# Value products on turned 16-bit planes, with values scaled by a power of two, in a macaron transformer layer

## The chip, the cores and the metric

The kernel runs on 1 core of one Trainium2 chip. The metric is the device time of one execution in microseconds; a time of the kernel is the median of several runs. The profile is one execution, taken by the hardware profiler.

## The reference

The input x is 4 batches of 512 tokens of 256 numbers in f32. The layer has three residual steps, each on a layernorm:

```
x = x + 0.5 * ffn(layernorm(x))
x = x + attention(layernorm(x))
x = x + 0.5 * ffn(layernorm(x))        # the same weights again

ffn(h):   shared = (silu(h @ Wsg) * (h @ Wsu)) @ Wsd            # 256 -> 256 -> 256
          top 2 of 16 experts by softmax(h @ router.T), weights normalised to 1
          routed = sum over the two of weight * (silu(h @ gate[e]) * (h @ up[e])) @ down[e]   # 256 -> 128 -> 256
          ffn = shared + routed
attention(h):  w = codes * repeat(scales, 32 rows)              # q, k, v, o: 256 x 2048, o: 2048 x 256
          q, k, v = h @ wq + bq, h @ wk + bk, h @ wv + bv       # 16 heads of 128
          out = softmax(q @ k.T / sqrt(128)) @ v                # for each batch and head, 512 x 512
          attention = out @ wo + bo
```

All of it is in f32. The kernel keeps that precision by splitting each operand of a product into a high and a low plane and adding three products: high with high, high with low, low with high.

## The kernel before, in words

One program runs each engine's instructions in the order written; engines wait for each other's counters (semaphores, named after the work they count). SP issues most transfers, in order: a wait in SP's program holds every transfer behind it.

The first ffn (0 to some 142 us): tokens are scattered by expert into `xs_dram` in memory, 48 tiles of 128 rows go through the experts (`tiles(0)`), and POOL gathers the results back (`fetch`, L618) into `comb` sums that VectorE adds to `X` (L1412). The second ffn after attention (913 to 1039 us) does the same with `tiles(1)`.

Attention has 64 units, one for a batch and a head. Heads are taken in 4 groups of 4 (NG, HG); unit u is head u % 4 of group u // 16, in batch u // 4 % 4. In the turn of unit u TensorE does the scores of unit u, the projections of q and k of unit u+1, the value products of unit u-1 and the output projection of unit u-2, and a block of v products for a later batch (`v_block`). ScalarE takes exp (L992) and the high plane of the probabilities (`p_a`, L1005); VectorE takes the maxima (L1532), the low plane (`p_b`, L1546) and low planes of q, k and v (`bias_lo` L1525, `v_lo` L1519). The planes of the probabilities are f16, and scaled by P_SCALE.

The probabilities must be turned before the value products. SP sends them through transposing transfers, two in a unit (`flip`, L464 to L471), into `turned[u % 2]`, still f16. POOL then casts each 128x512 block to fp32r into `PT` (`cast`, L682, eight in a unit), and TensorE's value products read `PT` and `V`, both fp32r (`pv`, L1958 to L1965):

```
ph, pl = m.PT[:, 0, kb, :], m.PT[:, 1, kb, :]
nc.tensor.matmul(bank[1][:], vh, ph, start=(kb == 0), stop=False)
nc.tensor.matmul(bank[1][:], vh, pl, start=False, stop=False)
ins = nc.tensor.matmul(bank[1][:], vl, ph, start=False, stop=(kb == QB - 1))
```

`v_hi` on ScalarE (L980) writes the high plane of V from the bank, `v_lo` the low one. The output projection is added to X by `y_add` (L1556) with the constant 1/P_SCALE.

Beside the casts POOL prepares weights at units given by two tables. `WEIGHTS_AT` (L399) places the attention weights: the four parts of v of group 0 at the start, of group 1 at units 4 and 5, of group 2 at 24 and 25, of group 3 at 40 and 41, two in each. One part is `scaled` (codes times scales, L660) and then `halved` into two planes (a copy L673 and a subtraction). `PRESPLIT` (L417) gives the units at which POOL splits one expert's weights for the second ffn (L697, L699); among others 26: 3, 27: 4, 42: 12, 43: 13. SP stores the split weights to `w_dram` right after the transposes of that unit (L524), having waited for POOL's split, and loads the raw weights of the next.

The second ffn's expert weights are loaded back by SP (`expert`, L537 to L587). The memory that they take is used by attention, so one goes in unit 51, one in 60, one in 61, two in 62, and eleven after the last unit, each behind a wait for what frees its place.

Of the kernel before, what the change touches and what calls it, by code (L numbers as in the profile page):

```python
# [5 lines left out]
P = 128  # L6
# [126 lines left out]
class Views:  # L133
# [13 lines left out]
    "wprep q k v s o y q_hi q_lo k_hi k_lo v_hi v_lo max exp sums rsum p_a p_b cast_pool o_hi o_lo y_add sh_out sh_in"  # L147
).split()


def build(nc, t):
    with ExitStack() as ctx:  # L152
# [43 lines left out]
        m.xs_dram = [nc.dram_tensor(f"xs_dram{f}", (XROWS, D), F32, kind="Internal").ap() for f in range(2)]  # L196
        m.xs_words = [xs.rearrange("n (d w) -> (n d) w", w=1) for xs in m.xs_dram]
        m.y_tiles = nc.dram_tensor("y_tiles", (NR * P, D), F32, kind="Internal").ap()
        m.sh_dram = nc.dram_tensor("sh_dram", (P, 2 * W_SH), F32, kind="Internal").ap()
        m.w_dram = nc.dram_tensor("w_dram", (NE, P, 2 * W_EX), F32, kind="Internal").ap()  # L200

# [10 lines left out]
        c = Carver(R, O_Z)  # L212
        m.Wv = c.cut(2 * 2 * KT * HG * HD).rearrange("p (g l k n) -> p g l k n", g=2, l=2, k=KT)
        m.V = c.cut(2 * 2 * QB * HG * HD).rearrange("p (i l b n) -> p i l b n", i=2, l=2, b=QB)
# [24 lines left out]
        m.length, m.cum, m.ahead = c.cut(SEG), c.cut(SEG), c.cut(SEG)  # L239
        c = Carver(tab)  # L240
        m.begin, m.shift, m.own, m.skipped = c.cut(SEG + 1), c.cut(SEG), c.cut(NE), c.cut(QB)
        assert CH <= 4 * D
        m.sg_first = Pw[:, 4 * D:4 * D + 2 * S].rearrange("p (j n) -> p j n", j=2)
        c = Carver(Pw)
# [154 lines left out]
def weight_work():  # L399

    work = {1: [("o", 0, 0)], 2: [("o", 0, 1)], 3: [("o", 0, 2)], 4: [("o", 0, 3)]}
    for g in range(1, NG):
# [6 lines left out]
        for hh in range(HG):  # L409
# [28 lines left out]
def sync_program(nc, sp, t, m, s):  # L438
# [103 lines left out]
    for u in range(UNITS):  # L542
        flip(u, 0)
        flip(u, 1)
        if u in PRESPLIT:
            presplit_out(PRESPLIT[u])
        for kind, g, hh in WEIGHTS_AT.get(u + 1, ()):
            part(part_of(kind, g, hh))
        if u == 11:
            sp.wait_ge(s["comb0"], B)  # L550
            sp.wait_ge(s["xta"], KT * B)
            sp.dma_start(m.bo, t["bo"].broadcast_to([P, D])).then_inc(s["bo_in"], 16)
        if u + 1 in PRESPLIT:
            presplit(PRESPLIT[u + 1])
        if u == EMPTY_FROM:
            empty_spare()
        if u == 51:
            sp.wait_ge(s["pre_out"], 16 * NE)
            sp.wait_ge(s["v"], 48)
            expert(0)  # L560
        if u == 60:
            sp.wait_ge(s["v"], 64)
            expert(1)
        if u == 61:
            sp.wait_ge(s["o"], UNITS - 4)
            expert(2)
        if u == 62:
            expert(3)
            expert(4)
# [5 lines left out]
    sp.wait_ge(s["y"], UNITS - 3)  # L575
    expert(8)
    sp.wait_ge(s["s"], 4 * UNITS)
    expert(12)
    sp.wait_ge(s["y"], UNITS - 2)
    expert(9)  # L580
    sp.wait_ge(s["o"], UNITS)
    for e in (13, 14, 15, 5, 6, 7):
        expert(e)
    sp.wait_ge(s["y"], UNITS - 1)
    expert(10)
    sp.wait_ge(s["y"], UNITS)
    expert(11)  # L587

    tile_loads(1)
    for b in range(B):  # L590
# [12 lines left out]
def pool_program(nc, pool, m, s):  # L603
# [50 lines left out]
    def scaled(kind, g, hh):  # L654
# [4 lines left out]
            st.link(nc.gpsimd.tensor_scalar(scales, scales, SM_SCALE, None, ALU.mult))  # L659
        st.link(nc.gpsimd.tensor_tensor(codes, codes, scales, ALU.mult))  # L660

    def halved(kind, g, hh):
        codes = m.raw[:, 0, part_of(kind, g, hh) % 4, :]
        if kind == "v":
            wait(pool, s["v"], 16 * g - 16)
            hi, lo = (m.Wv[:, g % 2, l, :, hh * HD:(hh + 1) * HD] for l in range(2))
            src = codes.rearrange("p (k n) -> p k n", k=KT)
        else:
            hi, lo = (m.Wh[:, hh, "qko".index(kind), l, :] for l in range(2))
            src = codes  # L670
# [7 lines left out]
        scaled(kind, g, hh)  # L678
        halved(kind, g, hh)

    def cast(u, l, kb):
        nc.gpsimd.tensor_copy(whole_into(m, l, kb), whole_block(m, u, l, kb)).then_inc(s["cast_pool"], 1)  # L682

    def casts(u):

        for half in range(2):
            pool.wait_ge(m.flipped[half], 16 * (u + 1))
        wait(pool, s["o"], u)
        for kb, l in ((0, 0), (0, 1), (1, 0), (1, 1), (2, 0), (2, 1), (3, 0), (3, 1)):
            cast(u, l, kb)  # L690

    def presplit(e):
        pool.wait_ge(s["pre_in"], 16 * (e + 1))
# [14 lines left out]
        fetch(0, 0, j)  # L708
    for value in values:
        scaled(*value)  # L710

    pool.wait_ge(s["r_dn"], NPAIR)
    halved(*values[0])
# [43 lines left out]
            place(q, j // QB, j % QB)  # L757

    for t in range(1, UNITS + 1):
        casts(t - 1)  # L760
        for part in WEIGHTS_AT.get(t, ()):
            weights(*part)
        if t == 1:
            stored(0, 3)
            pool.wait_ge(s["gu"], 8)
# [338 lines left out]
def dve_program(nc, dve, m, s):  # L1104
# [265 lines left out]
    def tiles(f):  # L1370
        for p in range(-1, NPAIR + 1):
# [254 lines left out]
    for u in range(1, PERIODS):  # L1626
# [25 lines left out]
        if u < UNITS:  # L1652
# [75 lines left out]
def pe_program(nc, pe, m, s):  # L1728
# [227 lines left out]
            .then_inc(s["s"], 1)  # L1956

    def pv(u, kb):  # L1958
        pe.wait_ge(s["cast_pool"], 8 * u + 2 * kb + 2)
        hh, par = u % HG, (u // HG) % 2  # L1960
        vh, vl = (m.V[:, par, l, kb, hh * HD:(hh + 1) * HD] for l in range(2))
        ph, pl = m.PT[:, 0, kb, :], m.PT[:, 1, kb, :]
        nc.tensor.matmul(bank[1][:], vh, ph, start=(kb == 0), stop=False)  # L1963
        nc.tensor.matmul(bank[1][:], vh, pl, start=False, stop=False)  # L1964
        ins = nc.tensor.matmul(bank[1][:], vl, ph, start=False, stop=(kb == QB - 1))  # L1965
        if kb == QB - 1:
            ins.then_inc(s["o"], 1)

# [219 lines left out]
```

## Time and profile before

| what | us |
|---|---|
| runs | 1041.21, 1042.12, 1042.37 |
| median of the runs | 1042.12 |
| the profiled execution | 1041.27 |
| its span | 1039.5 |

| engine | busy us | share of the span | instructions |
|---|---|---|---|
| PE (TensorE matmul) | 968.6 | 93% | 5314 |
| PEld (its weight loads) | 834.9 | 80% | 5314 |
| DVE (VectorE) | 798.2 | 77% | 1682 |
| ACT (ScalarE) | 676.1 | 65% | 1485 |
| POOL (GpSimd) | 627.7 | 60% | 916 |

PE's busy time counts the weight loads that lie beside a product apart, as PEld. The ends of matmuls are modelled, so the time of a product is read best from the distance between the starts of many. The mean granted clock of TensorE is 0.979 of full speed. A line of the timeline that ends in x8 stands for eight instructions in a row. SP's rows are its transfer queue (SPq): the start is the issue.

### The profile page before, as it was taken

Reading aid. Unit: us, or ns where it says so; the run is one execution under the profiler, and the core shown is the slowest. Engines: PE = TensorE matmul, PEld = TensorE weight load, DVE = VectorE, ACT = ScalarE, POOL = GpSimd, SP = SyncE. Lnnn points to the kernel's source line nnn. Section 1 sums busy time; section 2 is a strip of 40 time slices with the busy share of each in tenths; the row PEclk is TensorE's granted clock in tenths of the full one; section 3 lists DMA queues with packets and bytes.
Section 4 is the critical chain, followed back from the end, with each engine's and each line's share of the span. In section 5 each row is a group of like instructions: output and inputs, shape, how many; then the busy total and the mean of one; then the engine's idle time right before and its main releaser. Section 6 shows DMA issues by size and latency. Waiting matters only on the chain. (4 is left out here: it accounts for less than half of the span.)

```text
span 1039.5 us, 18753 instructions
## 1 busy us (share of the span) xinstructions
PE 968.6 (93%) x5314; PEld 834.9 (80%) x5314; DVE 798.2 (77%) x1682; ACT 676.1 (65%) x1485; POOL 627.7 (60%) x916
## 2 busy tenths in 40 slices
PE   5569999899999999999999999999999999778996
PEld 4459987677888888888888888888888888668995
DVE  7777567888887777778778787787878888567766
ACT  4645644767687777777677677777776766425662
POOL 1740448777346768667778667588744456861155
PEclk9869999999999999999999999999999999889999
DMA  9978652676545664787767887767855447897755
GB/s 307 311 255 245 199 192 71 151 155 116 101 82 127 146 138 81 171 210 149 176 152 172 203 219 171 172 165 148 207 117 105 94 82 172 222 413 263 233 172 179
DMA packets 329891, 183.07 MB, mean 176 GB/s; under 512 B 273344, under 2 KB 314944, under 8 KB 329152
## 3 DMA queue, kind: packets, MB, share of 16 engines
q1 hardware_dynamic: 323056, 155.66, 60.9%
q0 software_dynamic: 6432, 20.98, 6.0%
q10 hardware_dynamic: 304, 5.24, 1.5%
q8 instruction: 46, 0.75, 0.3%
q14 instruction: 53, 0.43, 0.1%
HBM read 73.31 MB, written 46.92 MB: 116 GB/s over the span
## 5 line engine op out<-in xcount | busy, mean ns | idle before, releaser
L682 POOL CAST R<-turned 128x512 fp32r<-128x512 f16 x512 | 290.3, 619 | 211.1 <-DMA turned<-work 148.7
L1722 PE MATMUL bank<-R 128*128 128x512 f32 (+2 forms) x1056 | 387.7, 367 | 17.2 <-DVE R L1360 6.3
L1723 PE MATMUL bank<-R 128*128 128x512 f32 (+2 forms) x1056 | 377.1, 357 | 0.0
L1724 PE MATMUL bank<-R 128*128 128x512 f32 (+2 forms) x1056 | 376.4, 356 | 0.0
L1722 PEld LDWEIGHTS bank<-R 128*128 128x128 f32 x1056 | 202.5, 192 | 50.0 <-issue 8.9
L1724 PEld LDWEIGHTS bank<-R 128*128 128x128 f32 x1056 | 202.2, 191 | 28.3
L1723 PEld LDWEIGHTS bank<-R 128*128 128x128 f32 x1056 | 202.7, 192 | 26.7
L992 ACT ACTIVATE bank<-bank,soft 128x512 f32<-128x512 f32 x256 | 170.3, 667 | 70.5 <-DVE soft L1532 70.5
L1525 DVE SCALAR_TENSOR_TENSOR R<-bank,bias,R 128x512 fp32r<-128x512 f32 x192 | 143.6, 749 | 62.4 <-ACT R L1012 35.9
L1532 DVE TENSOR_REDUCE soft<-bank 128x1 f32<-128x512 f32 x256 | 168.5, 686 | 24.9 <-PE bank L1724 24.9
L1546 DVE SCALAR_TENSOR_TENSOR work<-bank,soft,work 128x512 f16<-128x512 f32 x256 | 185.0, 741 | 0.8 <-ACT work L1005 0.8
L1005 ACT ACTIVATE work<-bank,soft 128x512 f16<-128x512 f32 x256 | 161.5, 683 | 14.2 <-DVE soft L1540 13.9
L618 POOL DMA_INDIRECT R<-y_tiles,gpos x48 | 46.8, 975 | 111.3 <-ACT work L916 61.1
L1963 PE MATMUL bank<-R 128*128 128x512 f32 x256 | 103.5, 404 | 5.1 <-DVE R L1525 2.9
L1964 PE MATMUL bank<-R 128*128 128x512 f32 x256 | 100.7, 394 | 0.0
L1965 PE MATMUL bank<-R 128*128 128x512 f32 x256 | 100.3, 392 | 0.0
L1012 ACT ACTIVATE R<-bank,bias 128x512 fp32r<-128x512 f32 x64 | 44.1, 688 | 77.1 <-PE bank L1965 77.1
L986 ACT ACTIVATE R<-bank,bias 128x512 fp32r<-128x512 f32 x128 | 87.1, 682 | 0.0
L1980 PE MATMUL bank<-R 128*128 128x256 f32 x256 | 72.7, 284 | 3.4 <-DVE R L1525 3.4
L610 POOL DMA_INDIRECT xs_dram<-work,pos x48 | 51.4, 1071 | 37.2 <-DVE pos L1236 23.0
L1982 PE MATMUL bank<-R 128*128 128x256 f32 x256 | 73.0, 285 | 0.0
L1981 PE MATMUL bank<-R 128*128 128x256 f32 x256 | 72.9, 285 | 0.0
(164 smaller groups left out, 1375.3 us busy)
## 6 DMA issues: line engine op xcount, KB each, us to landing
work<-in_parts SPq DMA_DIRECT2D x64, 256.0 KB, 3.6
work<-in_ffn_w SPq DMA_DIRECT2D x34, 384.0 KB, 4.8
work<-xs_dram SPq DMA_DIRECT2D x96, 128.0 KB, 2.8
y_tiles<-work SPq DMA_DIRECT2D x48, 256.0 KB, 3.1
w_dram<-work SPq DMA_DIRECT2D x16, 768.0 KB, 4.7
R<-w_dram SPq DMA_DIRECT2D x16, 768.0 KB, 11.6
y_tiles<-in_empty ACTq DMA_DIRECT2D x2, 2176.0 KB, 13.3
X<-in_x SPq DMA_DIRECT2D x4, 512.0 KB, 5.1
```

Source lines behind the costliest of these rows:

```text
L682: nc.gpsimd.tensor_copy(whole_into(m, l, kb), whole_block(m, u, l, kb)).then_inc(s["cast_pool"], 1)
L992: nc.scalar.activation(s_bank(m, qb)[:], s_bank(m, qb)[:], ACT.Exp, bias=m.mx[:, qb:qb + 1], scale=1.0, accum_out=m.sm[:, qb:qb + 1]).then ...
L1005: nc.scalar.activation(m.planes[:, qb, 0, :], s_bank(m, qb)[:], ACT.Copy, scale=m.ri[:, qb:qb + 1])\
L1525: v_.scalar_tensor_tensor(out=dst[:, 1, :], in0=bank[bk][:], scalar=m.bias[:, which, h:h + 1], in1=dst[:, 0, :].bitcast(F32), op0=ALU.add, ...
L1532: v_.reduce_max(m.mx[:, qb:qb + 1], s_bank(m, qb)[:], AX_X, negate=True).then_inc(s["max"], 1)
L1546: v_.scalar_tensor_tensor(out=m.planes[:, qb, 1, :], in0=s_bank(m, qb)[:], scalar=m.ri[:, qb:qb + 1], in1=m.planes[:, qb, 0, :], op0=ALU.m ...
L1722: nc.tensor.matmul(out, ah, bh, start=(i == 0 and first), stop=False)
L1723: nc.tensor.matmul(out, ah, bl, start=False, stop=False)
L1724: last = nc.tensor.matmul(out, al, bh, start=False, stop=(i == n - 1))
L1963: nc.tensor.matmul(bank[1][:], vh, ph, start=(kb == 0), stop=False)
L1964: nc.tensor.matmul(bank[1][:], vh, pl, start=False, stop=False)
L1965: ins = nc.tensor.matmul(bank[1][:], vl, ph, start=False, stop=(kb == QB - 1))
```

## The change

V becomes f16 in two planes in a tensor of its own, and the value products read the turned f16 planes where the transposes put them. To fit f16's range, the value weights of each group are multiplied by a power of two, `alpha`, found from the sum of the squares of the group's value weights, and `y_add` multiplies by its inverse. POOL's casts and `PT` go. The freed memory holds experts 0 to 4, which are loaded during attention; the order of the other loads changes.

```diff
+    return m.turned[u % 2][:, :, :, l, kb, :].rearrange("p h q n -> p (h q) n")   # whole_block
-        m.PT = c.cut(2 * QB * S).rearrange("p (l b n) -> p l b n", l=2, b=QB)
+             nc.sbuf_tensor("V", [P, 2, 2, QB, HG * HD], F16) as m.V, \
+EXPERT_AT = {30: 0, 31: 1, 41: 2, 45: 3, 46: 4, 52: 5, 60: 6, 61: 7, 62: 8}
+SCALED = {6: 1, 26: 2, 42: 3}
@@ flip
-        wait(sp, s["cast_pool"], 8 * (u - 1))
+        wait(sp, s["o"], u - 1)
@@ SP, units: the loads at 51, 60, 61 and 62 go, and instead
+        if u in EXPERT_AT:
+            e = EXPERT_AT[u]
+            sp.wait_ge(s["pre_out"], 16 * (e + 1))
+            if e >= 5:
+                sp.wait_ge(s["v"], 48 if e == 5 else 64)
+            if e == 8:
+                sp.wait_ge(s["o"], UNITS - 4)
+            expert(e)
@@ SP, after the last unit
-    sp.wait_ge(s["cast_pool"], 8 * (UNITS - 1))
+    sp.wait_ge(s["o"], UNITS - 1)
     sp.dma_start(m.sh_words, m.sh_dram).then_inc(s["sh_in"], 16)
...
-    (experts 8, 12, 9, 13, 14, 15, 5, 6, 7, 10, 11)
+    (experts 15, 11, 12, 9, 10, 13, 14)
@@ POOL, weights
+    def fold(a, n):
+        while n > 1:
+            n //= 2
+            st.link(nc.gpsimd.tensor_tensor(a[:, 0:n], a[:, 0:n], a[:, n:2 * n], ALU.add))
+    def group_scale(g):
+        squares, one_head = m.peaks, m.raw[:, 1, 2, :]
+        for i in range(HG):
+            codes = m.raw[:, 0, part_of("v", g, i) % 4, :]
+            st.link(nc.gpsimd.tensor_tensor(one_head if i else squares, codes, codes, ALU.mult))
+            if i:
+                st.link(nc.gpsimd.tensor_tensor(squares, squares, one_head, ALU.add))
+        fold(squares, KT * HD)
+        nc.gpsimd.dma_start(m.peak_dram[g:g + 1, :].rearrange("a p -> p a"), squares[:, 0:1])\
+            .then_inc(s["peak_out"], 16)
+        pool.wait_ge(s["peak_out"], 16 * (g + 1))
+        nc.gpsimd.dma_start(squares[:, 0:P], m.peak_dram[g:g + 1, :].broadcast_to([P, P])).then_inc(s["peak_in"], 16)
+        pool.wait_ge(s["peak_in"], 16 * (g + 1))
+        fold(squares, P)
+        nc.gpsimd.tensor_scalar(m.peak[:, 0:1], squares[:, 0:1], SMALLEST, None, ALU.add).then_inc(s["total"], 1)
+        pool.wait_ge(s["alpha"], 2 * g + 2)
+        heads = m.bias[:, 2, HG * g:HG * g + HG]
+        st.link(nc.gpsimd.tensor_scalar(heads, heads, m.alpha[:, g, 0:1], None, ALU.mult))
     def halved(kind, g, hh):
         if kind == "v":
+            st.link(nc.gpsimd.tensor_scalar(codes, codes, m.alpha[:, g, 0:1], None, ALU.mult))
-            cast(u, l, kb)
+    def value_weights(g, hh):
+        scaled("v", g, hh)
+        if hh == HG - 1:
+            group_scale(g)
+            for i in range(HG):
+                halved("v", g, i)
+    def turned(u):
+        for half in range(2):
+            pool.wait_ge(m.flipped[half], 16 * (u + 1))
@@ VectorE
+    def scale_of(g):
+        dve.wait_ge(s["total"], g + 1)
...
+        (five small steps on the bits of the sum: alpha and its inverse; .then_inc(s["alpha"], 1) twice)
     tiles(0)
+    scale_of(0)
...
+        if u in SCALED:
+            scale_of(SCALED[u])
-            ins = v_.scalar_tensor_tensor(out=x2, in0=bank[6 + i][:], scalar=1.0 / P_SCALE, in1=x2,
+            ins = v_.scalar_tensor_tensor(out=x2, in0=bank[6 + i][:], scalar=m.alpha[:, it // B, 1:2], in1=x2,
@@ TensorE, pv
-        pe.wait_ge(s["cast_pool"], 8 * u + 2 * kb + 2)
+        if kb == 0:
+            for half in range(2):
+                pe.wait_ge(m.flipped[half], 16 * (u + 1))
-        ph, pl = m.PT[:, 0, kb, :], m.PT[:, 1, kb, :]
+        ph, pl = (whole_block(m, u, l, kb) for l in range(2))
+        out = bank[1][:].rearrange("p (a n) -> p a n", a=QB)
```

`group_scale(0)` runs after the four `scaled` of group 0 and before the wait that precedes their `halved`. In units 5, 25 and 41 all four `halved` of the next group now follow `group_scale`; before, each followed its own `scaled`. `scale_of(g)` stands on VectorE at the end of units 6, 26 and 42, and POOL waits in `group_scale` until it is done.

## Rows read from the trace of the kernel before

**Rows 1.** Attention by window: busy PE PEld DVE ACT POOL, PEclk, DMA share, GB/s:

```profile
230.00:874.00 644.00, 640.54 (x3173) 541.50 (x3173) 516.79 (x918) 472.78 (x1063) 429.31 (x676) 1.00 0.67 146
```

**Rows 2.** Timeline of TensorE (start us, length us, instruction):

```profile
604.96 0.39 PE L1722 MATMUL bank<-R 128*128 128x512 f32 x1
...
611.53 0.39 PE L1724 MATMUL bank<-R 128*128 128x512 f32 x1
```

**Rows 3.** Timeline of TensorE, narrow products in bf16 after the last unit:

```profile
911.33 0.39 PE L1763 MATMUL bank<-A,one 128*128 128x64 bf16 x8
911.56 0.19 PE L1765 MATMUL bank<-A,one 128*128 128x64 bf16 x1
```

**Rows 4.** Timeline, VectorE in unit 1 and TensorE in the last unit:

```profile
207.57 2.01 DVE L1412 SCALAR_TENSOR_TENSOR X<-R,wt,X 128x256 f32<-128x256 f32 x1
...
907.70 0.48 PE L1963 MATMUL bank<-R 128*128 128x512 f32 x1
```

**Rows 5.** Timeline, POOL, VectorE and TensorE at the end of the first ffn:

```profile
124.57 3.21 POOL L660 TENSOR_TENSOR work<-work 128x256 f32<-128x256 f32 x4
...
152.53 0.98 POOL L618 DMA_INDIRECT work<-y_tiles,gpos  x1 [0.15 <-issue]
...
158.83 2.35 DVE L1412 SCALAR_TENSOR_TENSOR X<-work,wt,X 128x256 f32<-128x256 f32 x4
...
161.84 0.39 PE L1722 MATMUL bank<-R 128*128 128x256 f32 x1 [1.40 <-DVE R L1360]
```

**Rows 6.** Groups of POOL's instructions by form; last, its timeline:

```profile
L660 POOL TENSOR_TENSOR work<-work 128x256 f32<-128x256 f32 x64 | 49.1, 767 | 1.7
L673 POOL CAST R<-work 128x256 fp32r<-128x256 f32 x64 | 26.2, 409 | 17.9 <-PE bank L1724 13.9
L659 POOL TENSOR_SCALAR work<-work 128x256 f32<-128x256 f32 x16 | 13.9, 871 | 1.3
L697 POOL CAST work<-work 128x768 fp32r<-128x768 f32 x16 | 13.4, 836 | 0.0
L699 POOL TENSOR_TENSOR work<-work 128x768 fp32r<-128x768 f32 x16 | 29.5, 1846 | 1.3
...
899.26 1.24 POOL L745 TENSOR_TENSOR hot<-hot 128x64 f32<-128x64 f32 x4
```

**Rows 7.** DMA issues (count, KB each, median us to landing):

```profile
work<-xs_dram SPq DMA_DIRECT2D x96, 128.0 KB, 2.8
turned<-work SPq DMA_TRANSPOSE x128, 4.3
xs_dram<-work,pos POOLq DMA_INDIRECT x64, 3.9
```

**Rows 8.** Timeline of POOL, VectorE, SP and TensorE in units 25 to 27:

```profile
466.07 4.54 POOL L682 CAST R<-turned 128x512 fp32r<-128x512 f16 x8 [2.58 <-issue]
...
482.07 1.40 DVE L1546 SCALAR_TENSOR_TENSOR work<-bank,soft,work 128x512 f16<-128x512 f32 x2
...
484.40 0.75 DVE L1525 SCALAR_TENSOR_TENSOR R<-bank,bias,R 128x512 fp32r<-128x512 f32 x1 [0.94 <-ACT R L1012]
...
485.50 0.99 SPq L524 DMA_DIRECT2D w_dram<-work  x1
...
491.76 4.85 SPq L469 DMA_TRANSPOSE turned<-work  x2
...
502.71 0.40 PE L1963 MATMUL bank<-R 128*128 128x512 f32 x1
```

**Rows 9.** Timeline of SP and POOL around the transposes of unit 63:

```profile
891.57 1.18 SPq L538 DMA_DIRECT2D R<-w_dram  x2
894.98 8.53 SPq L469 DMA_TRANSPOSE turned<-work  x2
...
905.83 4.53 POOL L682 CAST R<-turned 128x512 fp32r<-128x512 f16 x8 [1.22 <-issue]
```

**Rows 10.** Busy us by window as in rows 1, end of the last unit:

```profile
896.00:908.00 12.00, 9.82 (x45) 8.23 (x44) 3.46 (x6) 2.43 (x5) 9.51 (x18) 0.72 1.12 266
```

More of the change, by code:

```diff
@@ L80 @@
 BLANKS = -(-(NR - 2 * FIRST_RUN) * P // REGION)
+SMALLEST = 1e-30
+EXPONENT = 23
+UP = 127 + 11 + 63
+DOWN = 254 - UP - 15
 COMBINE_AT = {21: (0, 1, 2), 22: (3, 4, 5), 23: (6, 7)}
@@ L91 @@
 O_T1 = O_Z + 25600
+FREE = 8192
+O_V = O_Z + FREE + 2 * 2 * KT * HG * HD
 R_WORDS = O_SMALL + 3072
@@ L146 @@
     "r_hhi r_hlo r_dn r_ev comb0 comb1 out "
-    "wprep q k v s o y q_hi q_lo k_hi k_lo v_hi v_lo max exp sums rsum p_a p_b cast_pool o_hi o_lo y_add sh_out sh_in"
+    "wprep q k v s o y q_hi q_lo k_hi k_lo v_hi v_lo max exp sums rsum p_a p_b peak_out peak_in total alpha o_hi o_lo y_add sh_out sh_in"
 ).split()
@@ L198, in build @@
         m.y_tiles = nc.dram_tensor("y_tiles", (NR * P, D), F32, kind="Internal").ap()
+        m.peak_dram = nc.dram_tensor("peak_dram", (NG, P), F32, kind="Internal").ap()
         m.sh_dram = nc.dram_tensor("sh_dram", (P, 2 * W_SH), F32, kind="Internal").ap()
@@ L211, in build @@
         m.hrT = c.cut(2 * 2 * 2 * P).rearrange("p (b l n) -> p b l n", b=2, l=2)
-        c = Carver(R, O_Z)
+        c = Carver(R, O_Z + FREE)
         m.Wv = c.cut(2 * 2 * KT * HG * HD).rearrange("p (g l k n) -> p g l k n", g=2, l=2, k=KT)
-        m.V = c.cut(2 * 2 * QB * HG * HD).rearrange("p (i l b n) -> p i l b n", i=2, l=2, b=QB)
+        assert c.at == O_V
+        c.cut(2 * QB * HG * HD)
         m.Wh = c.cut(HG * 3 * 2 * PART).rearrange("p (h a l n) -> p h a l n", h=HG, a=3, l=2)
@@ L241, in build @@
         m.begin, m.shift, m.own, m.skipped = c.cut(SEG + 1), c.cut(SEG), c.cut(NE), c.cut(QB)
+        m.alpha = m.own[:, 0:2 * NG].rearrange("p (g n) -> p g n", g=NG)
         assert CH <= 4 * D
@@ L254, in build @@
         m.raw = Rw[:, 0:2 * 4 * PART].rearrange("p (c b n) -> p c b n", c=2, b=4)
+        m.peaks = m.raw[:, 1, 0, :]
+        m.peak = m.raw[:, 1, 1, 0:4]
         s = {}
@@ L574, in sync_program @@
     sp.wait_ge(s["q"], UNITS)
-    sp.wait_ge(s["y"], UNITS - 3)
-    expert(8)
     sp.wait_ge(s["s"], 4 * UNITS)
+    expert(15)
+    sp.wait_ge(s["y"], UNITS - 2)
+    expert(11)
+    sp.wait_ge(s["y"], UNITS - 1)
     expert(12)
-    sp.wait_ge(s["y"], UNITS - 2)
+    sp.wait_ge(s["o"], UNITS)
     expert(9)
[L581 to L584, printed above, removed]
     expert(10)
     sp.wait_ge(s["y"], UNITS)
-    expert(11)
+    expert(13)
+    expert(14)
     tile_loads(1)
@@ L679, in weights @@
         halved(kind, g, hh)
-    def cast(u, l, kb):
-        nc.gpsimd.tensor_copy(whole_into(m, l, kb), whole_block(m, u, l, kb)).then_inc(s["cast_pool"], 1)
-    def casts(u):
+    def value_weights(g, hh):
[5 more added lines that the diff above has]
+    def turned(u):
         for half in range(2):
             pool.wait_ge(m.flipped[half], 16 * (u + 1))
-        wait(pool, s["o"], u)
-        for kb, l in ((0, 0), (0, 1), (1, 0), (1, 1), (2, 0), (2, 1), (3, 0), (3, 1)):
-            cast(u, l, kb)
     def presplit(e):
@@ L710, in pool_program @@
         scaled(*value)
+    group_scale(0)
     pool.wait_ge(s["r_dn"], NPAIR)
@@ L759, in pool_program @@
     for t in range(1, UNITS + 1):
-        casts(t - 1)
-        for part in WEIGHTS_AT.get(t, ()):
-            weights(*part)
+        turned(t - 1)
+        for kind, g, hh in WEIGHTS_AT.get(t, ()):
+            if kind == "v":
+                value_weights(g, hh)
+            else:
+                weights(kind, g, hh)
         if t == 1:
@@ L1402, in tiles @@
                 combine_block(f, 0, j // QB, j % QB)
+    def scale_of(g):
+        power, unit = m.peak[:, 1:2].bitcast(I32), 2.0 ** EXPONENT
+        dve.wait_ge(s["total"], g + 1)
+        st.link(v_.tensor_scalar(power, m.peak[:, 0:1].bitcast(I32), EXPONENT, None, ALU.logical_shift_right))
+        st.link(v_.tensor_scalar(power, power, 1.0, None, ALU.add))
+        st.link(v_.tensor_scalar(power, power, 1, None, ALU.logical_shift_right))
+        v_.tensor_scalar(m.alpha[:, g, 0:1].bitcast(I32), power, -unit, UP * unit, ALU.mult, ALU.add)\
+            .then_inc(s["alpha"], 1)
+        v_.tensor_scalar(m.alpha[:, g, 1:2].bitcast(I32), power, unit, DOWN * unit, ALU.mult, ALU.add)\
+            .then_inc(s["alpha"], 1)
     def combine_block(f, b, k, i):
@@ L1958, in pv @@
     def pv(u, kb):
-        pe.wait_ge(s["cast_pool"], 8 * u + 2 * kb + 2)
+        if kb == 0:
+            for half in range(2):
+                pe.wait_ge(m.flipped[half], 16 * (u + 1))
         hh, par = u % HG, (u // HG) % 2
         vh, vl = (m.V[:, par, l, kb, hh * HD:(hh + 1) * HD] for l in range(2))
-        ph, pl = m.PT[:, 0, kb, :], m.PT[:, 1, kb, :]
-        nc.tensor.matmul(bank[1][:], vh, ph, start=(kb == 0), stop=False)
-        nc.tensor.matmul(bank[1][:], vh, pl, start=False, stop=False)
-        ins = nc.tensor.matmul(bank[1][:], vl, ph, start=False, stop=(kb == QB - 1))
+        ph, pl = (whole_block(m, u, l, kb) for l in range(2))
+        out = bank[1][:].rearrange("p (a n) -> p a n", a=QB)
+        nc.tensor.matmul(out, vh, ph, start=(kb == 0), stop=False)
+        nc.tensor.matmul(out, vh, pl, start=False, stop=False)
+        ins = nc.tensor.matmul(out, vl, ph, start=False, stop=(kb == QB - 1))
         if kb == QB - 1:
```

21 lines of the change are left out of this document (3 added, 18 removed).

## The prediction

> **What bounds the kernel now.** I read the busy table by stretch first, then TensorE's instructions in order of time, then POOL, VectorE and the transfer queue around the places that the change touches. In the attention stretch TensorE has 640.54 us of work in 644.00 at the full granted clock [rows 1], while VectorE has 516.79 and POOL 429.31. The reader sees there that a nanosecond taken from a matmul is kept, that the casts on POOL are hidden, and that any wait put in front of TensorE is paid in full. One head of one batch (a unit; there are 64) takes about 11 us.
>
> **Value products.** Each unit has 12 of them, 128x512, now with fp32r on both sides. Thirty products run from 604.96 to 611.53, so 29 steps of 226.6 ns [rows 2]; 512 columns at 2.4 GHz are 213.3, so 13.3 ns lie beside the columns. The trace shows no 16-bit product of this width. The nearest are the bf16 ones of 64 columns: eight steps from 911.33 to 911.56 [rows 3], 28.8 ns each, against 26.7 for the columns, so 2.1 beside them. With that, a 16-bit product of 512 takes 215.4 and saves 11.2 ns (bounds: 0, if the extra belongs to the wide moving side in both types, and 13.3). Units 2 to 61: 60 x 12 x 11.2 ns = **-8.1 us** (0 to -9.6).
>
> The Trainium skill, TensorE: Matmul & The Clock Gate, section Back-to-back issue gap, says instead that a stream of weight loads and products reaches about 131 ns for 512 columns; by it the sum would hold about -69 us (720 x 95.6 ns). The steps of rows 2 are far above it.
>
> **Casts gone.** The 512 casts lie beside TensorE and give nothing inside the stretch. They count where they are last. In the last unit the value products begin at 907.70 [rows 4] and what follows them runs by 911.33 [rows 3]: 3.6 us against 12 x 0.2154 = 2.6. I take 0.9 there and the same in units 0 and 1 and in unit 62. In unit 1 VectorE also stretches beside the casts: one block of 128x256 takes 2.01 us at 207.57 [rows 4], against 2.35 for four at 158.83 [rows 5], so 1.4 more. Early: 2 x 0.9 + 1.4 = 3.2, of which I count **-2.5** (0 to -4), since other waits follow.
>
> **The scale, first group.** POOL must sum squares, fold them, send the 128 sums through memory twice and wait for VectorE. Seven products and additions at 0.767 + 0.05 between them are 5.7; fifteen folds, four of which take 1.24 [rows 6], are 2.7 for the eight of the first fold and 2.1 for the seven of the second. The two small transfers have no row; the nearest are 2.8 to land for SP's tile loads and 3.9 for POOL's scatters [rows 7]. I take 2.8, since these are far smaller (bounds 1.5 and 3.9), so 5.6 for both. With 0.3 for the last addition the chain is 16.4 us. The Trainium skill, DMA: Bandwidth & Descriptors, section Anatomy of one DMA, gives such a transfer a fixed cost of about 2.0 us; by it the chain would be 14.8. Rows 7 show nothing so short in the median.
>
> At the start the four planes are scaled by 127.78 [rows 5], so the sum is there at 144.2 and VectorE's five small steps (an estimate of 1.0) end at 145.2, just when it is needed. POOL then has 0.3 for the bias, and each plane's halving is 2.2 instead of 1.2 (0.87 + 0.41 + 0.77, a subtraction taken as long as a product, and gaps [rows 6]). The fourth gather, at 152.53 today [rows 5], comes at 145.2 + 0.3 + 4 x 2.2 + 3 x 1.1 = 157.6 and lands at 160.9; VectorE wants it at 158.83, and its next results hold TensorE, which already waits 1.40 for them at 161.84 [rows 5]. **+2.2** (0 to +6).
>
> **The scale, later groups.** The second (unit 6) has longer units to hide in and only VectorE's own 1.0 to pay: **+0.5** (0 to +3). The third and the fourth repeat one pattern, in units 26 and 42. POOL's turn of period 25 begins when the transposes of unit 24 have landed, 466.07 [rows 8]. With two planes to scale it is at 468.5, and 16.4 later, 484.9, the sum is there. VectorE comes to it at 483.47, waits 1.4, takes 1.0, and is 1.5 late for the instruction at 484.40, before which it idles 0.94 today [rows 8]. TensorE pays about 0.3 of that (0 to 3).
>
> The larger price is behind it on POOL and on SP. POOL stands still until VectorE's 485.9. Then come 0.3 for the bias, four halvings of 2.2, and only then the splitting of an expert's weights, 0.84 + 1.85 [rows 6], which ends at 497.8; today it is done by 485.4, since SP's store of it goes at 485.50 [rows 8]. SP's queue is in order: in unit 26 it waits for that splitting before it goes on to the transposes of unit 27. They go at 491.76 today [rows 8]. Now the store and the next load take 0.99 + 0.43 first, the transposes go at 499.2 and about 501.2, behind 1.1 MB of transfers. The second lands at 505.5 if it takes the median 4.3 [rows 7], and at 510.0 if it goes as in unit 63, where a pair issued at 894.98 behind two expert loads let the casts begin at 905.83 [rows 9], 10.85 later. There 1.5 MB stood in front, here 1.1, so I take 508.4. TensorE reaches the value products of unit 27 at 502.71 [rows 8], or 503.0 with the wait above: a stall of 5.4 (2.5 to 7). ScalarE and VectorE stand still with it, since they may not overwrite the planes either. After an idle stretch the granted clock falls: from 896 to 908, after waits on VectorE and SP, it is 0.72 of 2.4 GHz in the mean [rows 10], so part of the time at 1.2, and 12 us lose 3.4. I take 2.2 (0 to 3.4). Sum 0.3 + 5.4 + 2.2 = 7.9, twice: **+15.8** (5 to 24). Cover for this is nowhere: TensorE has 3.5 us of idle time in 644.
>
> **The end of attention.** Of eleven expert loads left there, four have gone to units 30 to 52, where no other weight moves, and one fewer precedes unit 63's transposes. That pair held SP for 8.53 us [rows 9] against 4.85 for a pair in unit 27 [rows 8]; with one load in front I expect half the difference, 1.8. With 0.9 in units 62 and 63 each and 0.6 for tile loads that now share the queues with fewer experts: **-4.2** (-2 to -6).
>
> **Sum.** -8.1 - 2.5 + 2.2 + 0.5 + 15.8 - 4.2 = +3.7 us on the profiled execution's 1041.27 (its span of 1039.5 and 1.77 around it), so 1045.0. The median of the runs shown, 1042.12, lies 0.85 higher, so **1046 us** for a median. The likeliest case alone runs from 1040 to 1053. A difference under 0.2%, 2.1 us, can't be told from no change.
>
> **Rivals.**
> - *Faster: the queue absorbs the late splitting.* If the transposes of units 27 and 43 land in 4.3 us and ahead of the 1.1 MB, TensorE waits about 2 us each time and its clock stays up: -8.1 - 2.5 + 2.2 + 0.5 + 4 - 4.2 = -8.1, so 1034. For it: TensorE waits nowhere on transposes today, and the first planes land well ahead of use (466.07 against a use some 4 us later). Against it: the order of SP's queue, and 12 us of POOL work that start only after VectorE. It decides when the pair lands within 5 us of its issue.
> - *No change.* The stall is there, but the clock stays up and the start costs nothing: 5.7 x 2 in place of 15.8, and 0 for 2.2, so -2.9, 1039; with some of the cost, 1040 to 1044.
> - *Slower: VectorE stands too.* If the two small transfers take 3.9 each and more beside the transposes, the sum comes 3 us later in all four groups, VectorE holds TensorE for it, and the splitting moves by as much: +3.7 + 3 + 2 x 3 = +12.7, so 1055.
> - *The products don't quicken.* If all 13.3 ns stay, -8.1 falls away: 1054. Against it the 2.1 ns of rows 3.
> - *The quick stream.* At 131 ns per product, as the Trainium skill's section above has it, the time would be 1046 - 61 = 985; rows 2 and 3 speak against it, as both follow the columns at 2.4 GHz.
>
> **How the numbers follow.** Likeliest case 0.40 (0.04 of it within 0.2%), queue absorbs 0.27, no change 0.11, VectorE stands too 0.12, products don't quicken 0.08, quick stream 0.02. Faster 0.29, same 0.15, slower 0.56. The range, 1033 to 1057, takes in the faster case's centre and the two slower ones'.
>
> **What would show it.** Right: value products 215 ns apart; SP waiting in units 26 and 42 for POOL's splitting; TensorE idle for 5 us before the value products of units 27 and 43 and its clock below 1.00 just after; VectorE waiting a microsecond or two at the end of units 26 and 42; the value products of unit 63 done in 2.6. Wrong: no idle TensorE in units 27 and 43 (then the change is faster by some 10 us), products still 226 ns apart, or VectorE held at the start.

## The result, and the profile after

The changed kernel takes 1086.62 us (median of 9 runs, 1080.52 to 1087.97) against 1042.21 us for the kernel before in the same sessions (10 runs). The ratio is 1.0417, 95% interval 1.0398 to 1.0436: slower by about 44 us, where 1046 was forecast.

Two lines of the page of the changed kernel:

```profile
span 1084.6 us, 18455 instructions
PE 974.2 (90%) x5314; PEld 779.3 (72%) x5314; DVE 799.0 (74%) x1702; ACT 675.3 (62%) x1485; POOL 392.8 (36%) x524
```

POOL is 235 us less busy: 290.3 us of casts are gone, and the search and the multiplications have come. No other engine has more than 6 us of work more, and the span is 45.1 us longer. So the time is in waits. TensorE's longest waits in the attention stretch (engine, tile, line, what it waited for: us in total, times, longest):

```profile
PE bank L1775 <- DVE R L1576: 20.3, 4, 6.6
PE bank L2019 <- DVE R L1576: 8.5, 5, 3.9
```

L1775 is the first product of a projection or score, L2019 the first value product of a unit. The second row names VectorE, which had long been done there: L2019 also waits for the transposes, and the second transpose of unit 27 landed at 535.67, while the product started at 535.90. The windows of the changed kernel around unit 26 (columns as in rows 1):

```profile
502.00:513.00 11.00, 6.66 (x30) 4.36 (x28) 2.13 (x5) 2.87 (x5) 2.36 (x9) 1.00 0.57 101
513.00:524.00 11.00, 9.43 (x37) 6.96 (x38) 8.78 (x19) 6.77 (x16) 9.34 (x15) 0.69 0.01 1
524.00:535.00 11.00, 8.29 (x43) 6.87 (x41) 4.84 (x8) 4.74 (x11) 4.38 (x3) 1.00 0.82 205
```

In rows 1 TensorE is busy for all but 3.5 us of 644. Here two holes stand, one in the first window and one in the third, and between them the mean granted clock is 0.69: part of the time at 1.2 GHz.

The first value product of each unit, in the two traces, shows where the 45 us arise (after minus before, us; a list worked out from their start times):

```
unit    0     5     6    25    26    27    28    41    42    43    44    60    63    last product
diff  17.1  14.8  23.6  21.1  29.5  33.2  34.1  32.8  41.3  45.3  46.9  45.2  43.0  44.4
```

So: +17.1 at the start, of which 2.2 come back by unit 5; +8.8 in unit 6; +13.0 in units 26 to 28 and +14.1 in units 42 to 44; between these the difference falls by 0.10 in a common unit; and the end of attention and the second ffn give back 0.8. All four rises are at the four searches for a scale. The timeline of the changed kernel at the first and the third of them:

```profile
128.42 1.31 POOL L678 TENSOR_TENSOR work<-work 128x256 f32<-128x256 f32 x2
...
136.84 0.62 POOL L682 DMA_DIRECT2D peak_dram<-work  x1 [0.31 <-POOL work L671]
144.82 0.57 POOL L685 DMA_DIRECT2D work<-peak_dram  x1 [7.36 <-DMA peak_dram<-work]
150.23 2.05 POOL L671 TENSOR_TENSOR work<-work 128x64 f32<-128x64 f32 x7 [4.84 <-DMA work<-peak_dram]
152.64 0.15 DVE L1446 TENSOR_SCALAR work<-work 128x1 int32<-128x1 int32 x1 [11.60 <-POOL work L688]
...
169.17 1.02 POOL L623 DMA_INDIRECT work<-y_tiles,gpos  x1 [0.15 <-issue]
...
489.85 1.31 POOL L678 TENSOR_TENSOR work<-work 128x256 f32<-128x256 f32 x2
...
497.95 0.62 POOL L682 DMA_DIRECT2D peak_dram<-work  x1 [0.29 <-POOL work L671]
505.70 0.56 POOL L685 DMA_DIRECT2D work<-peak_dram  x1 [7.13 <-DMA peak_dram<-work]
510.59 2.04 POOL L671 TENSOR_TENSOR work<-work 128x64 f32<-128x64 f32 x7 [4.33 <-DMA work<-peak_dram]
512.99 0.15 DVE L1446 TENSOR_SCALAR work<-work 128x1 int32<-128x1 int32 x1 [8.46 <-POOL work L688]
514.57 0.77 PE L1775 MATMUL bank<-R 128*128 128x512 f32 x1 [5.91 <-DVE R L1576]
523.90 1.85 POOL L733 TENSOR_TENSOR work<-work 128x768 fp32r<-128x768 f32 x1
525.77 0.33 SPq L535 DMA_DIRECT2D w_dram<-work  x1
526.69 6.86 SPq L480 DMA_TRANSPOSE turned<-work  x2
...
535.90 0.39 PE L2019 MATMUL bank<-turned,V 128*128 128x512 f16 x1 [3.62 <-DVE R L1576]
```

The reader sees the chain whole. At 136.84 and 497.95 a transfer of 128 numbers leaves, and POOL starts nothing for 8 us; the return takes another 5. VectorE stands in front of the sum for 11.60 and 8.46 us, and TensorE behind VectorE. Then POOL halves, splits an expert's weights until 525.75, and SP, which waits for that split, issues the transposes of unit 27 at 526.69; they hold the value products until 535.90.

### The profile page after: what moved, and what is told of

It reads as the page before. It is cut to its first block and busy times, and to the rows that moved or that the text cites. A ratio compares the mean times of both kernels' runs of the same rounds, so it can differ in the third digit from the quotient of the medians.

```text
span 1084.6 us, 18455 instructions
## 1 busy us (share of the span) xinstructions
PE 974.2 (90%) x5314; PEld 779.3 (72%) x5314; DVE 799.0 (74%) x1702; ACT 675.3 (62%) x1485; POOL 392.8 (36%) x524
## 5 line engine op out<-in xcount | busy, mean ns | idle before, releaser
L1775 PE MATMUL bank<-R 128*128 128x512 f32 (+2 forms) x1056 | 404.3, 383 | 48.8 <-DVE R L1576 21.8
L1777 PE MATMUL bank<-R 128*128 128x512 f32 (+2 forms) x1056 | 381.9, 362 | 0.0
L1776 PE MATMUL bank<-R 128*128 128x512 f32 (+2 forms) x1056 | 381.5, 361 | 0.0
L1775 PEld LDWEIGHTS bank<-R 128*128 128x128 f32 x1056 | 205.9, 195 | 88.8 <-issue 36.2
L1777 PEld LDWEIGHTS bank<-R 128*128 128x128 f32 x1056 | 205.0, 194 | 30.3
L1776 PEld LDWEIGHTS bank<-R 128*128 128x128 f32 x1056 | 205.9, 195 | 27.6
L1043 ACT ACTIVATE work<-bank,soft 128x512 f16<-128x512 f32 x256 | 161.5, 683 | 22.9 <-DVE soft L1591 13.3
L2019 PE MATMUL bank<-turned,V 128*128 128x512 f16 x256 | 99.2, 388 | 10.6 <-DVE R L1576 10.4
L2021 PE MATMUL bank<-turned,V 128*128 128x512 f16 x256 | 99.0, 387 | 0.0
L2020 PE MATMUL bank<-turned,V 128*128 128x512 f16 x256 | 99.0, 387 | 0.0
L665 POOL TENSOR_TENSOR work<-work 128x256 f32<-128x256 f32 x64 | 47.6, 744 | 120.6 <-DMA work<-in_parts 118.4
```

Of the source, the lines that this page charges most:

```text
L1043: nc.scalar.activation(m.planes[:, qb, 0, :], s_bank(m, qb)[:], ACT.Copy, scale=m.ri[:, qb:qb + 1])\
L1775: nc.tensor.matmul(out, ah, bh, start=(i == 0 and first), stop=False)
L1776: nc.tensor.matmul(out, ah, bl, start=False, stop=False)
L1777: last = nc.tensor.matmul(out, al, bh, start=False, stop=(i == n - 1))
L2019: nc.tensor.matmul(out, vh, ph, start=(kb == 0), stop=False)
L2020: nc.tensor.matmul(out, vh, pl, start=False, stop=False)
```

## Experiments

Two theories stand at the start. Theory A says that the chain that finds the scale is the whole loss, through the two small transfers. Theory B says that the turned planes read in place, the new wait of the transposes, or the expert loads inside attention hold TensorE too.

### The scale fixed

```diff
     def scale_of(g):
-        dve.wait_ge(s["total"], g + 1)
...
+        for each in range(NG):
+            v_.memset(m.alpha[:, each, 0:1], 16.0).then_inc(s["alpha"], 1)
+            v_.memset(m.alpha[:, each, 1:2], 2.0 ** -19).then_inc(s["alpha"], 1)
     def group_scale(g):
-        squares, one_head = m.peaks, m.raw[:, 1, 2, :]
...
-        nc.gpsimd.tensor_scalar(m.peak[:, 0:1], squares[:, 0:1], SMALLEST, None, ALU.add).then_inc(s["total"], 1)
-        pool.wait_ge(s["alpha"], 2 * g + 2)
+        if g == 0:
+            pool.wait_ge(s["alpha"], 2 * NG)
-SCALED = {6: 1, 26: 2, 42: 3}
+SCALED = {}
```

> The changed kernel without the search for the scale: no squares, folds, small transfers or sums, and the power of two is the constant 16, set once on VectorE. Value products, halvings with their multiplication, and the expert loads stay as changed. Theory A (the scale's chain on POOL is the whole loss): the 14.8 at the start, 8.8 in unit 6, 13.0 in unit 26 and 14.1 in unit 42 go, about 1036 us, and VectorE and TensorE stand nowhere in units 6, 26, 42. Theory B (the turned planes read in place, the transposes that now wait for the value products, or expert loads inside attention hold TensorE too): part of the stalls stays, 1050 or more.

Measured: 1033.24 us, ratio to before 0.9921 (0.9903 to 0.9938). Every hole is gone: the first value product stands 2.5 us later than before in unit 5, 0.03 earlier in unit 25, 2.5 earlier in unit 42 and 4.4 earlier in unit 60. So theory A holds for the total: without the search the change is a gain of 8 us, and the planes read in place cost nothing.

### The chain without its two transfers

```diff
     def group_scale(g):
-        nc.gpsimd.dma_start(m.peak_dram[g:g + 1, :].rearrange("a p -> p a"), squares[:, 0:1])\
-            .then_inc(s["peak_out"], 16)
-        pool.wait_ge(s["peak_out"], 16 * (g + 1))
-        nc.gpsimd.dma_start(squares[:, 0:P], m.peak_dram[g:g + 1, :].broadcast_to([P, P])).then_inc(s["peak_in"], 16)
-        pool.wait_ge(s["peak_in"], 16 * (g + 1))
```

> The changed kernel without the two small transfers in the scale's chain, so each partition takes its own sum; squares, folds, the wait for VectorE and all else stay. Theory A1 (the two transfers, 7.5 to 8.3 and 5.4 us with their waits, are what makes the chain late): the chain is 10 us instead of 23, VectorE waits under 1 us in units 6, 26 and 42, the start loses 4 instead of 15, and only a late splitting is left in units 27 and 43: about 1046 us. Theory A2 (the squares and folds on POOL, or POOL's standing still until VectorE's turn, are the loss): over 1065.

Measured: 1046.65 us, ratio 1.0042 (1.0026 to 1.0059). At the start, in unit 6 and in unit 26 the difference to before is that of the fixed scale to within 0.4 us (2.2 in unit 5, 2.4 in unit 6, 0.0 in unit 26): squares and folds are hidden, the transfers were not. But units 27 and 43 still rise by 3.6 each and unit 28 by 0.9, since POOL still stands until VectorE's turn. SP's queue and TensorE in this kernel:

```profile
496.26 0.33 SPq L535 DMA_DIRECT2D w_dram<-work  x1
...
497.17 6.56 SPq L480 DMA_TRANSPOSE turned<-work  x2
...
506.34 0.56 PE L2014 MATMUL bank<-turned,V 128*128 128x512 f16 x1 [3.59 <-DVE R L1571]
```

The transposes of unit 27, at 491.76 in rows 8, go 5.4 us later, behind the store, and TensorE stands for 3.59. That is the queue step of the prediction, alone. The end of attention gives nothing back here (4.8 in unit 60, 5.9 at the last product), as in the changed kernel; the account of the prediction comes to that.

### The splits moved away

```diff
-PRESPLIT = {21: 0, 22: 1, 23: 2, 26: 3, 27: 4, 33: 5, 34: 6, 35: 7, 36: 8, 37: 9, 38: 10, 39: 11, 42: 12, 43: 13,
+PRESPLIT = {21: 0, 22: 1, 23: 2, 29: 3, 30: 4, 33: 5, 34: 6, 35: 7, 36: 8, 37: 9, 38: 10, 39: 11, 45: 12, 46: 13,
```

> The changed kernel with the splitting of experts 3, 4, 12 and 13 moved from units 26, 27, 42 and 43 to 29, 30, 45 and 46; nothing else. Theory C (SP's queue holds the transposes of units 27 and 43 behind a late splitting, 3.7 to 4.0 us each and about 1 to 1.6 behind it): 1076 us, with the 8.4 us waits of VectorE in units 26 and 42 unchanged. Theory D (the transposes are late only because VectorE's own planes are): 1086.

Measured: 1072.95 us, ratio 1.0307 (1.0284 to 1.0330), under the changed kernel by 13.7 us in the medians and 11.5 by the two ratios. TensorE's waits in attention:

```profile
PE bank L1775 <- DVE R L1576: 19.1, 4, 6.6
PE bank L2019 <- DVE R L1576: 3.7, 4, 2.7
```

The first row is as it was; the second has fallen from 8.5 to 3.7, and of this 2.7 is a new one in unit 47, beside the places to which the splits went. Units 27 and 43 rise no more (26.9 and 26.8; 32.3 and 32.2). Theory C holds. Of the 10.6 us expected, 8.3 arise where the edit works: between units 25 and 60 the difference rises by 15.8 instead of 24.1. This profile also stands 2.4 better in unit 5 (12.4 against 14.8) and gains 3.4 more at the end, where the two programs are the same.

### Other small transfers

```diff
-        nc.gpsimd.dma_start(m.peak_dram[g:g + 1, :].rearrange("a p -> p a"), squares[:, 0:1])
-        nc.gpsimd.dma_start(squares[:, 0:P], m.peak_dram[g:g + 1, :].broadcast_to([P, P]))
+        if g == 0:
+            pool.sem_inc(s["folded"], 1)
+        else:
+            nc.gpsimd.dma_start(m.wide_dram, squares[:, 0:P]).then_inc(s["peak_out"], 16)
...
+            nc.gpsimd.dma_start(squares[:, 0:P], m.wide_dram[0:1, :].broadcast_to([P, P])).then_inc(s["peak_in"], 16)
@@ SP, after the first ffn's stores
+    sp.wait_ge(s["folded"], 1)
+    sp.dma_start(m.peak_dram[0:1, :].rearrange("a p -> p a"), m.peaks[:, 0:1]).then_inc(s["one_out"], 16)
+    sp.wait_ge(s["one_out"], 16)
+    sp.dma_start(m.peaks[:, 0:P], m.peak_dram[0:1, :].broadcast_to([P, P])).then_inc(s["one_in"], 16)
```

> The changed kernel with other small transfers, to price them. For the first group SP's queue issues the same two in place of POOL's. For the others POOL's queue sends 512 bytes from each partition in place of 4 (all but the first partition's row is then left out of the sum), and the return is the same. Theory Q (POOL's queue makes them slow): SP's land in 2 to 4 us each, POOL's 512-byte one still in 7 or more. Theory S (128 elements of 4 bytes make the first slow): POOL's first falls from 7.5 to the 5 of the return, and SP's first still takes 7. Neither: all stay.

Measured: 1076.26 us in its only run, so the argument rests on its transfers and not on its total. SP's two, then POOL's for the third group with VectorE's step:

```profile
144.72 0.45 SPq L547 DMA_DIRECT2D peak_dram<-work  x1
156.86 0.32 SPq L549 DMA_DIRECT2D work<-peak_dram  x1
```

```profile
498.04 0.61 POOL L690 DMA_DIRECT2D wide_dram<-work  x1 [0.30 <-POOL work L676]
500.20 0.56 POOL L692 DMA_DIRECT2D work<-wide_dram  x1 [1.56 <-DMA wide_dram<-work]
503.38 2.05 POOL L676 TENSOR_TENSOR work<-work 128x64 f32<-128x64 f32 x7 [2.62 <-DMA work<-wide_dram]
...
505.78 0.15 DVE L1456 TENSOR_SCALAR work<-work 128x1 int32<-128x1 int32 x1 [1.50 <-POOL work L698]
```

Theory S holds and theory Q falls. With 4 bytes from each partition SP's queue is no quicker than POOL's: it waits 12.1 us from 144.72, among other transfers, and unit 0 stands 25.0 later than before instead of 17.1. With 128 times the bytes POOL's first transfer takes 2.2 us from issue to the next step in place of 7.8, and VectorE waits 1.50 in place of 8.46; from unit 25 to unit 28 the difference rises by 7.5 instead of 13.0. The Trainium skill, DMA: Bandwidth & Descriptors, section Specifications, says that below 512 bytes the engines read, modify and write; the trace agrees that such pieces are slow (7.5 to 7.9 us against 1.9 to 3.8 for the landing), and no run here shows whether they are read first. The return has the same form in both and lands in 3.1 to 4.3 instead of 4.6 to 5.3. In the other three kernels with 4 bytes it takes 3.3 to 6.8, so the ranges overlap, and nothing follows from the difference.

### The chain cut into turns

```diff
-SCALED = {6: 1, 26: 2, 42: 3}
+SPREAD = {6: 1, 25: 2, 41: 3}
+TOTAL = {7: 1, 26: 2, 42: 3}
+SCALED = {7: 1, 26: 2, 42: 3}
+APPLY = {8: 1, 27: 2, 43: 3}
-            at = 4 + hh // 2 if g == 1 else first - 8 + hh // 2
+            at = 4 + hh // 2 if g == 1 else first - 9 + hh // 2
@@ POOL, gathers of the first batch; three squares stand ahead of them
         fetch(0, 0, j)
+        if j == 2:
+            scaled(*values[HG - 1])
+            square(0, HG - 1)
+        if j == 3:
+            fold(m.peaks, KT * HD, 16)
+        if j == 4:
+            fold(m.peaks, 16)
+            send(0)
+    spread(0)
+    total(0)
```

The tables give POOL's turns for the second transfer, the last folds and the four halvings, and the unit of VectorE's step.

> The changed kernel with the scale's chain cut into steps in different turns of POOL, so that no engine waits for a transfer: squares and first transfer in one unit, second transfer in the next, last sum in a third, VectorE's step at the end of units 7, 26 and 42, halving in the turn after; for the first group the squares and transfers stand between POOL's gathers. Work and transfers are as many as in the change. Theory A: 1034 us, the 13 us of transfers are hidden, the start costs at most the 3 us of longer halvings. Theory B: 1050 or more.

Measured: 1037.91 us, ratio 0.9968 (0.9948 to 0.9988), where 1034 was expected. The work and the transfers are the same, each as slow as before (POOL waits 4.02 and 4.78 for them at the start, where nobody needs it), and TensorE stands for none of them. 4.1 us of the start remain at unit 5.

### The multiplication where V leaves the bank

```diff
@@ halved, kind "v"
-            st.link(nc.gpsimd.tensor_scalar(codes, codes, m.alpha[:, g, 0:1], None, ALU.mult))
@@ v_hi, on ScalarE
-        nc.scalar.activation(m.V[:, n // 4 % 2, 0, n % 4, :], bank[bk][:], ACT.Copy).then_inc(s["v_hi"], 1)
+        nc.scalar.activation(m.V[:, n // 4 % 2, 0, n % 4, :], bank[bk][:], ACT.Copy,
+                             scale=m.alpha[:, n // 16, 0:1]).then_inc(s["v_hi"], 1)
@@ v_lo, on VectorE
-        v_.tensor_tensor(m.V[:, par, 1, n % 4, :], bank[bk][:], m.V[:, par, 0, n % 4, :], ALU.subtract)\
+        v_.scalar_tensor_tensor(out=m.V[:, par, 1, n % 4, :], in0=bank[bk][:], scalar=m.alpha[:, n // 16, 0:1],
+                                in1=m.V[:, par, 0, n % 4, :], op0=ALU.mult, op1=ALU.subtract)\
```

> The staged kernel with one more step off POOL: the value weights are not multiplied by the power of two; ScalarE and VectorE multiply by it when they take V out of the bank, an operand of instructions that stand there anyway. Halving is then as in the kernel before, and its place too. Theory A (the 4.1 us lost at the start of the staged kernel, 2.5 with the fixed scale, are the four longer halvings between POOL's gathers): the start costs nothing, 1032 to 1034 us. Rival (the start is lost to the squares and folds between the first gathers, or to VectorE's five steps): 1037 as staged.

Beside these lines each halving is back behind its own `scaled`, VectorE scales the bias, and the steps of the third and the fourth group come a unit later than in the staged kernel.

Measured: 1033.49 us, ratio 0.9922 (0.9896 to 0.9948). At unit 5 the difference to before is 0.6 instead of 4.1. Single profiles differ there by as much as 2.4 with the same program, so the waits decide. TensorE's waits from 120 to 240 us for the VectorE results that come behind the gathers are, in order, in the kernel before, with the fixed scale, in the staged kernel and here:

```profile
PE bank L1722 <- DVE R L1360: 2.6, 2, 1.4
PE bank L1756 <- DVE R L1385: 4.7, 2, 3.4
PE bank L1802 <- DVE R L1425: 6.3, 2, 5.0
PE bank L1801 <- DVE R L1419: 2.6, 2, 1.4
```

The fourth gather, in the staged kernel and in this one:

```profile
158.53 1.03 POOL L626 DMA_INDIRECT work<-y_tiles,gpos  x1
```

```profile
154.03 0.98 POOL L627 DMA_INDIRECT work<-y_tiles,gpos  x1 [0.15 <-issue]
```

Theory A holds: the longer halvings alone, with the fixed scale, bring 2.1 of the 3.7 us that the staged kernel loses at this wait, and without them the whole loss is gone, though squares, folds and VectorE's steps are still there. This version is 0.8% faster than the kernel before. It finds the scale from the weights, as the change does, and takes what the fixed scale takes.

### Experts late again

On the fixed scale, to price the expert loads:

```diff
-EXPERT_AT = {30: 0, 31: 1, 41: 2, 45: 3, 46: 4, 52: 5, 60: 6, 61: 7, 62: 8}
+EXPERT_AT = {51: (0,), 60: (1,), 61: (2,), 62: (3, 4)}
@@ SP, after the last unit
+    for e in (8, 5, 6, 7):
+        expert(e)
     sp.wait_ge(s["s"], 4 * UNITS)
     expert(15)
```

> The kernel with the fixed scale, and the expert loads in attention put back to one in unit 51, 60 and 61 and two in 62, so that eleven are left for the end instead of seven. Theory E (the earlier loads shorten the end of attention, some 2 us by the transposes of unit 63): about 1036 to 1038 us, against 1033 for the fixed scale, with the value products of unit 63 later by 2 to 4. Rival F (the loads are hidden either way): 1033, no difference there.

Measured: 1039.70 us, ratio 0.9971 (0.9962 to 0.9980), so by the two ratios the loads inside attention are worth 5.2 us (4.4 between the two profiled spans, 1034.6 and 1030.2). Theory E holds. The value products of unit 63 stand 8.6 before those of the kernel before, against 8.3 with the fixed scale, but this profile is ahead by 1.7 already in unit 5, where the two programs are the same. From unit 60 to unit 63 it gains 2.6, against 4.0, and has a wait there that the fixed scale has not:

```profile
899.09 0.38 PE L1998 MATMUL bank<-turned,V 128*128 128x512 f16 x1 [1.35 <-DMA turned<-work]
```

So the transposes of unit 63 cost some 1.4 us, where 2 to 4 were expected. The larger part, 4.5 us, is lost behind them, mostly at the first tiles of the second ffn. Waits of TensorE, then of SP, then POOL's last scatter, with the experts late:

```profile
PE bank L1864 <- DMA work<-xs_dram: 3.0, 1, 3.0
...
SPq L506 <- DMA xs_dram<-R,fill: 10.3, 1, 10.3
...
931.80 0.97 POOL L829 DMA_INDIRECT xs_dram<-R,fill  x1 [2.15 <-DMA R<-w_dram]
```

And with the fixed scale:

```profile
SPq L506 <- DMA xs_dram<-R,fill: 7.8, 1, 7.8
...
930.07 0.97 POOL L831 DMA_INDIRECT xs_dram<-R,fill  x1 [0.31 <-issue]
```

POOL's last scatter waits for the last expert to land (2.15), SP's tile loads wait for the scatter, and TensorE for the tiles (3.0).

## Why the prediction was wrong, step by step

- **The small transfers: the step that failed.** The prediction took 2.8 each, between 1.5 and 3.9; they took, with their waits, 8.0 and 5.4 at the start and 7.8 and 4.9 for the third group. The nearest rows [rows 7] were of the right queues and the wrong shape: pieces of a kilobyte a row. The prediction even lowered its value because the transfers are small. All the other terms of the chain came nearly as worked out: the seven products and additions 5.2 (128.42 to 133.64, where the first fold begins) for 5.7, the first folds 2.9 for 2.7, the second 2.05 for 2.1. The whole chain is 24.2 at the start and 23.1 in unit 26 instead of 16.4 (from its first square to VectorE's step).
- **The start.** The sum came at 152.6 instead of 144.2, VectorE, which should have met it, stood 11.60, and the fourth gather left at 169.17 instead of 157.6. TensorE loses twice by it: it is 8.3 us behind once VectorE has stood (0.6 of it from before the search), and loses 8.7 more where VectorE waits for the gathers, which stand behind the halvings, and these behind VectorE. Of the latter the longer halvings are the part that was forecast, with 2.2: with the fixed scale TensorE loses 3.4 there, and the fourth gather leaves at 157.09. VectorE held at the start was one of the signs that the prediction named for being wrong.
- **Unit 6.** +0.5 forecast, +8.8 measured; the longer units were to hide a chain of 16.4, and a chain longer by 7 stood out by as much (VectorE waits 6.75 there).
- **Units 26 and 42.** Forecast +7.9 each, measured 13.0 and 14.1. VectorE's wait was forecast at 1.4 and is 8.46 and 8.90, which is 8.4 and 8.6 for TensorE, clock included, instead of 0.3. The queue behind it is as forecast in kind: SP waited for the split, the transposes went late, TensorE stood 3.6 and 3.9 us at the value products (5.4 forecast), and 0.9 and 1.6 followed in the next unit with the clock (2.2 forecast). The run without the transfers leaves just that, the run with the splits moved takes just that away.
- **Value products.** Forecast 215.4 ns, and 11.2 saved. In the changed kernel twelve of unit 25 begin at these times:

```profile
501.78 0.39 PE L2019 MATMUL bank<-turned,V 128*128 128x512 f16 x1
...
504.16 0.38 PE L2021 MATMUL bank<-turned,V 128*128 128x512 f16 x1
```

  Eleven steps of 216.4 ns, 10.2 less than in rows 2. A unit is 0.10 us shorter (the difference falls by 0.10 from unit to unit), 6 us in all where 8.1 were forecast; of the 0.12 that twelve products save 0.02 are lost in each unit, and where was not found. The step held; the rival in which nothing quickens fell, and so did the quick stream. The Trainium skill, TensorE: Matmul & The Clock Gate, section Back-to-back issue gap, also gives an isolated product the time of its columns at 2.4 GHz and 2.5 ns more, which makes an estimate of 215.8 here; the trace agrees with that one, 216.4, and shows it in a stream.
- **Casts.** -2.5 forecast; the start gives back 2.2 by unit 5, 1.7 from unit 0 to unit 2 in the best kernel. Held. Inside the stretch, where the prediction has them give nothing, the casts were not quite free: the difference falls by 0.8 in unit 17 of every version, and again in unit 28 where no stall covers it; a cast holds the value products ahead of the latter in the kernel before (0.15 us at 505.31).
- **The end.** -4.2 forecast. With the fixed scale the difference goes from -4.4 in unit 60 to -9.3 at the last product, 5.0 gained. The size is near, but in good part by luck. The forecast rested on the transposes and the casts. Yet in the kernel before TensorE goes from other products (907.59) straight to the value products of unit 63 (907.70), so the transposes held nothing there; they do so only once the clock is up, as the run with the experts late shows (1.35). And about 3 of the 5.0, an estimate, are the clock. The value products of unit 62, which step 0.43 us apart from 897.17 to 899.31, take 4.6 us against 2.6 with the fixed scale, and the work from 902.96 to 907.70 takes 4.74 against 3.35. The kernel before is at 0.72 there [rows 10], the fixed scale at 1.00 from 888 to 906. The casts give 0.9 in unit 63, as forecast. In the changed kernel the difference goes only from 45.2 to 44.4. Into the output projection ahead of the value products of unit 63 both gain 2.9; then the granted clock parts them. First the changed kernel, then the fixed scale, around these products:

```profile
950.00:956.00 6.00, 5.10 (x30) 2.62 (x29) 2.46 (x17) 0.69 (x1) 4.75 (x5) 0.73 1.00 387
```

```profile
900.00:906.00 6.00, 4.76 (x39) 3.34 (x38) 3.24 (x18) 0.69 (x1) 4.78 (x5) 1.00 0.99 357
```

  At 0.73 the value products of unit 63 took 4.0 us, at 1.00 2.8, and by their end 3.1 of the 4.2 us between the two have arisen. The other kernels with the same loads fall in line: the three at 1.00 in the 6 us from the start of these products gain 3.5 to 4.4 from unit 60 to the last product, and the two at a lower clock (0.55 without the two transfers, 0.78 with the other small transfers) lose 1.0 and gain 0.7. Why the clock fell in some and not in the others, and the rest of the 4 us, stay open.
- **The rivals.** "VectorE stands too" had the right place and mechanism, priced by transfers of 3.9: 3 us for each group, and 1055. Measured are 8.4 to 8.8 in units 6, 26 and 42, and more at the start, where the late sum is paid twice. Even the upper bounds of the prediction's own terms, all taken together, add up to +31, or 1073, and its range ended at 1057: the bounds of one unknown were set by rows that could not bound it.

## What to carry to other kernels

To bound a transfer that a trace does not show, look for rows of the same piece size before rows of the same queue: here 4 bytes from each partition took two to four times as long as 512. A long chain on a slack engine is nearly free when each of its waits stands in another turn (1086.62 to 1037.91 with the same work), and dear when the engine that everyone follows waits for its end. Look behind a late step in every queue it feeds: here a split behind a halving held the transposes, and a multiplication cost nothing once it was an operand of an instruction that stood there anyway.

## What the runs showed of the hardware

- From SBUF to memory, 128 pieces of 4 bytes land in 7.5 to 7.9 us from POOL's queue in the changed kernel (four times; 6.8 to 8.9 in sixteen over four kernels) and in 12.1 from SP's, among other transfers; 128 of 512 bytes in 1.9, 1.9 and 3.8.
- A 16-bit product of 512 columns has 3.1 ns beside its columns (216.4 against 213.3), an fp32r one 13.3 [rows 2].
- After 5.9 us in which TensorE waited, its products step 0.43 us apart at 514.57, the lower of its two levels (1.2 GHz), and the mean granted clock is 0.69 from 513 to 524.
- In the 12 us ahead of the value products of unit 63 the mean granted clock is 1.00 in four of the eight changed versions and 0.80 to 0.86 in the other four, which issue the same products there; what decides it stays open.
